# Four slots for stored rows, and one-hots made by VectorE instead of ACT, in an attention pass over a sorted edge list

**Trace summary.** One profiled execution on the slowest core, in us unless ns is written; L12 is line 12 of the kernel. 1 busy time (PEld: TensorE's weight loads), 2 busy tenths in 40 slices (PEclk: granted clock), 3 DMA queues, 4 the chain that ended last, 5 costly groups with the idle time before them and its releaser, 6 DMA issues. The chain is left out here.

```text
span 7815.5 us, 129305 instructions
## 1 busy us (share of the span) xinstructions
PE 5954.8 (76%) x26609; PEld 4406.2 (56%) x26610; DVE 4015.4 (51%) x9097; ACT 2176.9 (28%) x6109; POOL 5064.5 (65%) x5128
## 2 busy tenths in 40 slices
PE   4789878978987896898788645565678786787777
PEld 3568667856765784676456533444444563454445
DVE  6566556655665665666223556666642342333234
ACT  4333333333333333333344343333220000000000
POOL 1777677677767776774777264433237777777776
PEclk9899989989998998899689967777776897887789
DMA  6444444444444444443333265544323333333333
GB/s 195 129 133 133 130 131 134 125 137 133 134 129 132 133 132 125 136 140 97 103 102 101 68 238 195 176 163 149 128 82 105 108 109 100 107 109 97 107 108 106
DMA packets 428876, 996.45 MB, mean 127 GB/s; under 512 B 125696, under 2 KB 195968, under 8 KB 412288
## 3 DMA queue, kind: packets, MB, share of 16 engines
q0 software_dynamic: 245760, 673.51, 30.1%
q1 hardware_dynamic: 125616, 206.49, 8.1%
q10 hardware_dynamic: 57296, 114.45, 4.3%
HBM read 858.93 MB, written 135.14 MB: 127 GB/s over the span
## 5 line engine op out<-in xcount | busy, mean ns | idle before, releaser
L287 POOL DMA_INDIRECT ring<-node_table,idx x4608 | 4548.3, 987 | 1978.5 <-issue 1775.2
L599 PE MATMUL psAT<-ring,S 128*128 128x256 f32 x7600 | 1945.6, 414 | 157.6 <-DVE AGG L742 123.1
L256 DVE SCALAR_TENSOR_TENSOR S<-iota,block_start,dst_f 128x512 f32<-128x512 f32 x1710 | 1282.1, 750 | 1280.7 <-PE psAT L914 659.5
L599 PEld LDWEIGHTS psAT<-ring,S 128*128 128x128 f32 x7600 | 1532.3, 207 | 515.3 <-DVE S L256 206.6
L914 PE MATMUL psAT<-ring,S 128*128 128x256 f32 x4560 | 1458.6, 462 | 447.3 <-DVE AGG L1010 216.6
L914 PEld LDWEIGHTS psAT<-ring,S 128*128 128x128 f32 x4560 | 930.2, 222 | 976.3 <-issue 504.9
L804 DVE TENSOR_TENSOR ring<-ring,psE 128x256 f32<-128x256 f32 x2560 | 937.4, 418 | 712.4 <-DMA ring<-node_table,idx 498.3
L682 ACT ACTIVATE ring<-ring 128x256 f32<-128x256 f32 x2560 | 904.2, 409 | 984.2 <-DVE ring L804 980.5
L1170 POOL DMA_INDIRECT ring<-att_table,idx x512 | 515.4, 1007 | 713.3 <-ACT idx L1368 447.7
L540 PE MATMUL psE<-we_stk,stk 128*128 128x256 bf16 x2560 | 404.3, 281 | 356.3 <-DVE ring L804 343.7
L358 PE MATMUL psAT<-ring,S 128*128 128x256 f32 x1520 | 468.6, 453 | 103.7 <-ACT ring L409 54.3
(11 more groups left out here) (323 smaller groups left out, 5037.2 us busy)
## 6 DMA issues: line engine op xcount, KB each, us to landing
stk<-stack_table SPq DMA_DIRECT2D x320, 256.0 KB, 2.9
ring<-node_table,idx POOLq DMA_INDIRECT x4608, 2.8
rows_table<-ring SPq DMA_DIRECT2D x64, 1072.0 KB, 4.7
ring<-rows_table ACTq DMA_DIRECT2D x64, 1072.0 KB, 5.1
node_table<-tab ACTq DMA_DIRECT2D x237, 128.0 KB
stack_table<-stk SPq DMA_DIRECT2D x64, 256.0 KB, 2.2
ring<-att_table,idx POOLq DMA_INDIRECT x512, 2.8
tab<-in_x ACTq DMA_DIRECT2D x33, 128.0 KB
```

The source lines that it names most:

```text
L256: nc.vector.scalar_tensor_tensor(S[:, 4 * g:4 * g + 4, :], iota[:, :].unsqueeze(1).to_broadcast([P, 4, P]), block_start[:, bass.ds(blk, 1) ...
L287: nc.gpsimd.indirect_dma_start(ring[:, q, 0:gw], None, table, bass.IndirectOffsetOnAxis(ap=idx[:, q:q + 1], axis=0)).then_inc(gathered[q], 16)
L599: ins = nc.tensor.matmul(psA[:, 0:D], S[:, u, :], ring[:, U * ob + u, 0:D], start=(u == 0), stop=(u == U - 1))
```

**Starting point.**

| what | value |
|---|---|
| median of the runs | 7816.6 us |
| the profiled execution | 7817.34 us, span 7815.5 us |
| mean granted PE clock | 0.866 |
| attention pass (gathers start 4474.6, POOL's last 5581.6) | about 4474 to 5700 us |
| busy from 4474 to 5700 (1226 us) | PE 702.02, DVE 748.13, ACT 400.11, POOL 515.43 us |
| ACT's one-hots, 4470 to 5650 | Square 78.2 + 78.2 us, Relu 36.7 + 36.7 us |
| ACT's offsets for them, 4470 to 5650 | 19.2 us |

**Task.**

```python
h = (x @ W).reshape(n, H, C)                      # 4096 x 8 x 32
a_src = jnp.sum(h * att_src, axis=-1)
a_dst = jnp.sum(h * att_dst, axis=-1)
alpha = jax.nn.leaky_relu(a_src[src] + a_dst[dst], NEG_SLOPE)
amax = jax.ops.segment_max(alpha, dst, num_segments=n)
amax = jnp.where(jnp.isfinite(amax), amax, 0.0)
ex = jnp.exp(alpha - amax[dst])
denom = jax.ops.segment_sum(ex, dst, num_segments=n)
coef = ex / (denom[dst] + 1e-16)
msg = h[src] * coef[:, :, None]
out = jax.ops.segment_sum(msg, dst, num_segments=n)
return out.reshape(n, H * C) + bias
```

**Modification.**

`row_slots` gets four slots instead of two, the second two in the free tensor `Y`. `load` is issued four octets ahead instead of two, and waits for its own slot's last use. `hots` goes from ACT's program. `hot` on DVE makes both kinds of one-hots in the form that `further` had, and `open_octet`, which now also reads the octet's span, makes those of the first block: for the first octet of a pair right after `scan`, for the second right after the first one's `merge`. PE waits for them by fours.

```diff
             def row_slots(ob):
-                return ring[:, AR + U * (ob % 2):AR + U * (ob % 2) + U, :]
+                if ob < 2:
+                    return ring[:, AR + U * ob:AR + U * ob + U, :]
+                return more_rows[:, U * (ob - 2):U * (ob - 2) + U, :]
...
                                 if first:
-                                    if u == 0:
-                                        pe.wait_ge(first_hot, h + 1)
+                                    if u % 4 == 0:
+                                        pe.wait_ge(first_hot, U * h + u + 4)
...
-                    def hots(h, half):
-
-                        lo, _ = span_of(act, h)
-                        if not isinstance(h, int) or h >= 2:
-                            act.wait_ge(first_picked, h - 1)
-                        nc.scalar.activation(offsets[half], dst_f[:, bass.ds(U * h, U)], ACT.Identity,
-                                             bias=block_start[:, bass.ds(lo, 1)], scale=-1.0)
-                        act.drain()
-                        for u in range(U):
-                            nc.scalar.activation(hot_sets[half][:, u, :], iota[:, :], ACT.Square,
-                                                 bias=offsets[half][:, u:u + 1])
-                        act.drain()
-                        nc.scalar.activation(hot_sets[half], hot_sets[half], ACT.Relu, bias=ones[:, 0:1], scale=-1.0
-                                             ).then_inc(first_hot, 1)
...
-                        act.wait_ge(rows_used, OB * i + ob + 3)
+                        act.wait_ge(rows_used, OB * i + ob + 1)
...
-                        if picking:
-                            hots(2 * n, 0)
                         ahead(i, ob, 1, exp)
-                        if picking:
-                            hots(2 * n + 1, 1)
                         ahead(i, ob, 2, look_up)
-                        ahead(i, ob, 2, load)
+                        ahead(i, ob, OB, load)
...
-                    def merge(h, spans_to):
+                    def hot(h, b, q, made):
+                        for g in range(2):
+                            nc.vector.scalar_tensor_tensor(
+                                hot_sets[q][:, 4 * g:4 * g + 4, :],
+                                iota[:, :].unsqueeze(1).to_broadcast([P, 4, P]), block_start[:, bass.ds(b, 1)],
+                                dst_f[:, bass.ds(U * h + 4 * g, 4)].unsqueeze(2).to_broadcast([P, 4, P]),
+                                ALU.add, ALU.is_equal).then_inc(made, 4)
+
+                    def open_octet(h, half, spans_to):
 
                         lo, cnt = span_of(dve, h)
                         dve.reg_mov(spans_to[0], lo)
                         dve.reg_mov(spans_to[1], cnt)
+                        hot(h, lo, half, first_hot)
...
                         if picking:
                             scan(n)
+                            open_octet(2 * n, 0, next_dve[2 * ob])
...
                         if picking:
                             merge(2 * n, next_dve[2 * ob])
+                            open_octet(2 * n + 1, 1, next_dve[2 * ob + 1])
```

More of the change, by code:

```diff
@@ L1107, in attention_pass @@
             hot_sets = [flat(t[:, :, :]).bitcast(BF16).rearrange("p (u e) -> p u e", u=U) for t in (tin, tT, tT2)]
-            offsets = [small2[:, U * n:U * n + U] for n in range(3)]
             picks_b = scale_row[:, 0:MT * PW // 2].bitcast(BF16).rearrange("p (t w) -> p t w", w=PW)
@@ L1111, in attention_pass @@
             FLAG = 2.0 ** 126
+            more_rows = Y[:, 0:2 * U * RW].rearrange("p (t w) -> p t w", w=RW)
             shift_now, shift_new, decay = vn[:, :], be_in[:, :], be_row[:, :]
@@ L1307, in sums @@
                                 ins = nc.tensor.matmul(bank, S_att[ob if first else OB][:, u, :],
-                                                       ring[:, AR + U * (ob % 2) + u, 0:AW],
+                                                       row_slots(ob)[:, u, 0:AW],
                                                        start=(u == 0), stop=(u == U - 1))
@@ L1420, in step @@
                     def step(i, ob, picking):
-                        n = 2 * (i + 1) + ob
                         if not isinstance(i, int):
@@ L1441, in _ @@
                     load(0, 1)
-                    hots(0, 0)
-                    hots(1, 1)
                     scores(0, 2)
                     scores(0, 3)
-                    hots(2, 0)
-                    hots(3, 1)
+                    load(0, 2)
+                    load(0, 3)
                     exp_decay(0)
@@ L1541, in merge @@
                         dve.reg_mov(spans_to[1], cnt)
+                        hot(h, lo, half, first_hot)
+                    def merge(h, spans_of_h):
+                        lo, cnt = in_range(dve.snap(spans_of_h[0])), dve.snap(spans_of_h[1])
                         def further(b):
[L1544 to L1549, removed]
+                            hot(h, in_range(b), 2, rest_hot)
                         def take(b):
@@ L1746, in _ @@
                         split_picks(n)
-                        merge(2 * n, now_dve[2 * n])
-                        merge(2 * n + 1, now_dve[2 * n + 1])
+                        for half in range(2):
+                            open_octet(2 * n + half, half, now_dve[2 * n + half])
+                            merge(2 * n + half, now_dve[2 * n + half])
                     new_shift()
```

**Predicted.** The prediction took VectorE to set the pace of the attention pass: 7816.6 + 90 (added one-hots) - 60 (slots) - 15 (shorter waits for the picks) = about 7832 us, range 7785 to 7866 us.

**Outcome.** About level: a run takes 0.41% more time than it did.

The kernel takes 7855.75 us (median of 8 runs, 7844.35 to 7858.96) against 7818.78 us before (8 runs, 7811.89 to 7832.86): a difference of medians of 37 us. The ratio worked out from the runs is 1.0041, interval 1.003 to 1.0052, or 23 to 41 us slower.

The account below looks back on a forecast made before the run.

Parts of the forecast that it names:

- VectorE as the pace-setter: In the attention pass VectorE, busy about 60%, sets the pace; most idle time is dispatch, drains and branches between dependent operations.
- The added work: First one-hots on VectorE: two operations of 0.706 us for each of 64 octets, 90 us, hardly any in idle time.
- the forecast 15 us: Of VectorE's 80.3 us waiting for the products in psV, 15 us saved where ACT's one-hots had come last.
- The long waits for the picks: VectorE's long psV waits, such as 4.33 us, end when PE has done a further block's sums, then picks; ACT was ready.
- The reads of the spans only move: Reading the octets' spans on VectorE changes place only; no time was counted for it in the sum.
- The slots: Four slots load an octet's stored rows a whole group earlier, giving back 60 of VectorE's 64.5 us waits for them.
- The strongest way to the other side: VectorE's new work hides in the psV waits: 90 - 64.5 - 70, time about 7772 us.

**Why the prediction was right.**

**The main cause.** The kernel is 32 us slower (ratio 1.0041, 1.003 to 1.0052) because moving the one-hots from ACT to VectorE lays 86 us of work on the engine that sets the pace of the attention pass, of which 68 us show in the pass, while the four slots for stored rows give back only 35 us. With the slots alone the pass took 1208.0 us against 1242.8 us, with the one-hots moved alone 1310.9 us, with both 1271.7 us. Issuing the new one-hots a second time, read by nobody, added 83.2 us of VectorE work and 78.6 us of pass. The time grew by 69 us (medians) to 76 us (ratios). That shows that work added to VectorE's queue is paid nearly whole, which leaves little for the handing over from one engine to another.

**VectorE as the pace-setter, though busy about 60%: right.** It is busy 756.13 of 1242.8 us before, yet little of the idle time was room for more work: of the added one-hots 68 of 86 us were paid, of those added once more 83 to 94%. The prediction put most of the idle time down to dispatch, drains and branches. For nearly half of it, 230 of 487 us, the profile names no engine; which of the three stands there no run shows.

**The added work, forecast as 90 us less 15 us by which waits for the picks would shorten, 75 us: right in kind, measured 68 us in the pass.** The work was 86.4 us, near what 62 like operations (43.8 us) had said. With the one-hots alone moved the idle time fell by 18.4 us. Where it fell differs by octet, which the prediction did not say: with VectorE making the one-hots of the first octets of the pairs only, the pass grew by 42.9 us for 41.8 us of work; of the second octets only, by 26.1 us for 42.6 us. ACT used to start those of the second octet behind the exponents, and the wait for PE's picks fell by 16.8 us (88.3 to 71.5 us) once VectorE made them. The waits for the picks themselves fell by more than the forecast 15 us, from 89.0 us to 67.1 us with the one-hots alone and from 88.3 to 62.9 us on top of the four slots; longer gaps elsewhere took part of it back, so the 15 us were sized well as a net, not as that wait.

**The long waits for the picks are set by PE's sums: right.** In the kernel with the change PE idled 5.60 us for the one-hots of a further block, summed for 5.41 us and only then picked, and VectorE waited 3.56 us. Sorted by what PE did just before its picks, 47.0 of the 80.3 us (11 of 27 waits) before the change stood behind PE's sums and 25.1 us behind ACT's one-hots; with the change 53.3 of 62.9 us stood behind the sums. With the second octet's one-hots put behind those of the further blocks, that wait was 2.49 us at the same place, and all such waits 47.8 instead of 62.9 us; the pass was 10.4 us shorter. So some of the price came from the place, as the prediction said, but a small part.

**"The reads of the spans only move": in the main right, but not for nothing.** Gaps without a named engine before VectorE's one-hots for the picks, before the merge and before the one-hots of the sums' further blocks came to 40.5 + (34.2 - 8.7) + 13.8 = 79.8 us before and 54.4 + 39.7 + 3.3 = 97.4 us after, 18 us more (8.7 us is a single gap that was a wait for PE's first picks). Over the whole pass such gaps rose from 221 to 237 us. This stands inside the net of the term above, against the shorter waits for PE. The split rests on what the profile names for each gap; no run changed the reads alone.

**The slots, forecast as 60 us back of 64.5 us: the term that was mis-sized, measured 35 us in the pass and 25 to 52 us in the time.** The load was issued four octets ahead instead of two, and the wait for the stored rows went whole: 64.5 us, or from 67.0 to 3.9 us of idle time before the operation that had waited. The prediction had checked that the look-up products would be there by then, and they were: the wait left at the place it had looked at was 0.25 us. It did not ask what came behind. VectorE then waited longer for PE: 9.7 us more for PE's transposes and 6.9 us more for its sums. A further 13.3 us came back where a group of four octets ends and the next begins (before the weighing of the rows), in gaps for which no engine is named. This is why the outcome lies above the forecast of 7832 us, which was 15 us over the time before where the kernel came out 23 to 41 us over: the slots gave 25 us less than forecast, and the added work, 7 us cheaper than forecast, made up for a part of it. The measured 7855.75 us lies inside the stated range of 7785 to 7866 us, 10 us under its upper end.

**The strongest way to the other side, new work hiding in the waits for the picks: did not come.** Those waits fell only from 89.0 to 62.9 us, not by 70 us. What was left stood for the most part (53.3 us) behind PE's sums, and at the place looked at these had themselves waited for VectorE.

**What stays open** is what the gap at the turn of a group waits for. It was 3.0 to 6.9 us at the groups inside the loop, with no engine named, and under 1 us at the last group, whose code stands behind the loop. In the stretch looked at with the slots alone, ACT's exponents had been ready for 5 us when the gap ended. The row of the last group, in the kernel before:

```profile
5667.87 2.36 DVE L1689 TENSOR_TENSOR ring<-ring 128x1024 f32<-128x1024 f32 x2 [0.27 <-issue]
```

The Trainium skill, page "Runtime: NRT & Kernel Launch", section "Instruction fetch mechanics", says that a taken branch to a place outside the window of two pages makes the engine fetch the target before it can go on. The trace agrees in that the gap shows at the jump back and not where the code runs on; that it is a fetch, and why the gaps sum to 74.7 us with the slots alone and 61.3 us before, was not tried.

**What to carry to other kernels.**

An engine that is busy 60% of the time can still be the one that every added operation is paid on. Before work is moved to it, look at what its gaps end with. Here the gaps at the reads of a register value did not fill with work put behind them (94.1 and 89.7 us), and waits for another engine filled only where that engine had been waiting for a third one, ACT, and not for VectorE. When a wait is taken away, follow the engine to its next one: here 63 us of removed idle time were worth 35 us. If work must go to the busy queue, put it where the other engine has a long piece in hand; the same operations behind the one-hots that PE was waiting for cost 10 us less in the pass.

**What the runs showed of the hardware.**

The mean granted TensorE clock of the pass, with the same 4056 matmuls each time, was 0.74 before (pass 1242.8 us), 0.72 with the change (1271.7 us), 0.71 with the one-hots alone (1310.9 us) and 0.70 with them issued twice (1350.3 us). PE was busy 716.17, 719.41, 740.76 and 729.86 us of these, a share that falls from 58 to 54%. The shortest pass, with the slots alone (1208.0 us), had 0.73, not more than before, so the clock did not simply follow the length. What it feeds back into the time of the pass was not isolated.

A read of an octet's span into VectorE's registers, followed by an operation that uses it, left VectorE idle for 1.71 and 2.21 us at the two places shown in the timelines, and for 0.7 to 2.55 us over the 64 of the kernel with the change (94.1 us in all). Doubling the work behind it left nearly the same idle time (89.7 us, before the added pair).
